# Softmax attention with queries and keys in two float32r parts, score products as pairs of row tiles, and one ring of 1024-score places

## The chip, the cores and the metric

The kernel runs on all 8 cores of one Trainium2 chip, in one launch. Each core holds the whole input and does an eighth of each layer's work; in the stage that is changed, every core computes all 16 heads for its own 512 queries against all 4096 keys. The metric is the time on the device of the slowest core, in microseconds (us).

## What is computed

The reference is a four-layer network on a 4096 x 256 input: a Taylor-feature linear attention, an FP4 feed-forward, a state-space layer, and a last layer with softmax attention and a mixture of experts. Only the softmax attention of the last layer, and the projection of its keys, values and queries, are touched:

```python
x = x + _L1_ffn_ref(_layernorm(x, axis=-1), ...)
# inside, H = 16 heads of Dh = 16 features, T = 4096 tokens:
q = (x @ Wq + bq).reshape(B, S, H, Dh)
k = (x @ Wk + bk).reshape(B, S, H, Dh)
v = (x @ Wv + bv).reshape(B, S, H, Dh)
scores = jnp.einsum('bqhd,bkhd->bhqk', q, k) / jnp.sqrt(jnp.float32(Dh))
attn = jax.nn.softmax(scores, axis=-1)
ctx = jnp.einsum('bhqk,bkhd->bqhd', attn, v).reshape(B, S, D)
```

## The kernel before, in words

`project_keys_values` (from L1610) goes over 8 blocks of 512 tokens and one block of the core's own queries. Per block: TensorE transposes the normalised input and multiplies it by the weights, each product as three float32r products (`multiply`, L98 to L100). ScalarE moves the keys out of PSUM twice, as float32 (`rest`, L1781) and as the first bfloat16 part (L1783). VectorE subtracts (L1691) and casts the second part (L1692), GpSimd makes the third (L1666), and SyncE writes the three parts to DRAM (L1654). VectorE also moves the values (L1698) and gathers the core's own tokens (`select_own`, `norm_own`); the queries' transposes wait for `norm_own` (L1683).

`softmax_attention` (from L1833) loads each head's stack: 6 slots of 16 rows for the products of parts that matter (96 rows), and 3 rows for the negated row maximum in three parts (99 rows). All of a head's 4096 keys stand in the columns of `kst`, its 512 queries in those of `qst`. SyncE's queue loads a head's stack by 12 DMAs (L1902, L1904), three heads ahead, and writes each head's maxima by 3 DMAs (L1910).

The softmax needs the row maximum before the exponential. So each head's scores are computed twice: first with queries on the partitions for the maxima (`item("max")`, 32 products of 128 x 512 per head, L2008, each reduced by VectorE, L1953, into `pm`), and 11 steps later with keys on the partitions for the exponentials (`scores`, L2030). A head has 8 steps of 512 keys. The hand-written list `steps` gives each step four maxima products of a later head, beside two halves of scores (`sc`, 2 x 1024 columns, two products each) and, at the end of the step, the value products of the step before (`values(t - 1)`, L2040: four tiles of 32 columns side by side in the array, float32). TensorE's order in a plain step is: 2 maxima, half 0 (2 products), 1 maximum, half 1 (2 products), 1 maximum, `values(t - 1)`.

ScalarE does the exponentials, 1024 columns at a time (L1943). The products for maxima go through `ring`, three places of one PSUM bank, and each waits until the place was read three items before (`ring_free`). In the same ring go `turn` (transpose of the maxima, L2013, which VectorE splits into three bfloat16 parts, L1964 to L1967) and `fold` (four products that sum the four column groups of `acc`, L2017, then the division by VectorE, L1971 and L1973). `leave` (L1979) is VectorE's copy of `acc` to `ub`, once per head. `first` holds the work before step 0: all maxima of head 0, its `turn` and 12 maxima of head 1. The last 11 of the 128 steps have no maxima.

## Time and profile before

| | before |
|---|---|
| median of 3 runs | 1971.3 us (1968.09 to 1971.94) |
| the profiled execution | 1970.97 us |
| its span, slowest core (cores 0 to 7: 1958.9 to 1969.2) | 1969.2 us |
| TensorE matmul busy | 1741.4 us (88%) |
| VectorE busy | 1603.4 us (81%) |
| ScalarE busy | 881.4 us (45%) |
| GpSimd busy | 436.1 us (22%) |
| projection of keys, values, queries | about 1397 to 1480 us |
| maxima ahead of the first step | 1480 to 1509.6 us |
| the 128 softmax steps | 1509.6 to 1897.8 us |

Busy time is the time in which the engine executes an instruction; a matmul's recorded time holds its way through the array, so that matmuls overlap and their starts tell more than their durations. The profile's timeline gives the start, the time and the engine of each instruction, runs of the same instruction merged with their count; in brackets stands idle time before it and what released it. Groups of instructions by line give the count, the busy time and the mean of one. The table of stretches gives each engine's busy time between two moments, and the granted TensorE clock as a share of 2.4 GHz.

### The profile page before, as it was taken

To read this page: it belongs to the slowest core of one execution; us is meant where nothing else is said; L and a number is where in the kernel's file an instruction comes from. 1 tells how busy PE (TensorE), PEld (TensorE's weight loads), DVE (VectorE), ACT (ScalarE), POOL (GpSimd) and SP (SyncE) were. 2 spreads that over 40 slices of the span, in tenths; PEclk is the share of its full clock that TensorE was granted. 3 is DMA by queue.
4 is the path that set the end of the run, shared out by engine and by line. 5 is a ranking of instruction groups with operands and counts; after the bars stand their busy time and mean duration, and the time that the engine had idled before them with its cause. 6 is when DMAs were issued, how large, how long until landed. Compare 5 with 4: busy or idle time off the path is not lost. (4 is left out here: it accounts for less than half of the span.)

```text
span 1969.2 us, 51939 instructions; the slowest of 8 cores (1958.9 to 1969.2 us)
## 1 busy us (share of the span) xinstructions
PE 1741.4 (88%) x22300; PEld 1249.3 (63%) x22300; DVE 1603.4 (81%) x2879; ACT 881.4 (45%) x1386; POOL 436.1 (22%) x375
## 2 busy tenths in 40 slices
PE   6999999999999998678787799997668999999977
PEld 4777788878787787568777777776651333333323
DVE  6988888888887876799999757777778888888826
ACT  5444444444444442322222265552542666666651
POOL 2000000000000000487878524542332000000000
PEclk9999999999999999798999999998785999999988
DMA  4000000000000000300000000000145222112000
GB/s 142 3 3 14 16 13 15 14 14 13 13 6 3 3 3 3 92 1 1 1 1 1 11 9 1 1 1 0 41 120 118 37 37 37 37 37 37 1 0 11
DMA packets 34963, 44.90 MB, mean 23 GB/s; under 512 B 6824, under 2 KB 32304, under 8 KB 33200
## 3 DMA queue, kind: packets, MB, share of 16 engines
q1 hardware_dynamic: 34448, 40.75, 8.2%
q8 instruction: 178, 2.92, 0.6%
q10 hardware_dynamic: 288, 0.84, 0.2%
q14 instruction: 49, 0.40, 0.1%
HBM read 31.56 MB, written 9.96 MB: 21 GB/s over the span
## 5 line engine op out<-in xcount | busy, mean ns | idle before, releaser
L1953 DVE TENSOR_REDUCE soft_pm<-soft_ring 128x1 f32<-128x512 f32 x512 | 318.0, 680 | 40.7 <-PE soft_ring L2008 40.3
L1943 ACT ACTIVATE soft_pk<-soft_sc 128x1024 f32<-128x1024 f32 x256 | 248.3, 1021 | 169.0 <-PE soft_sc L2030 168.9
L535 ACT ACTIVATE tay_pk<-tay_sc 128x1024 f32<-128x1024 f32 x64 | 65.7, 1027 | 270.5 <-PE tay_ob L107 268.8
L2008 PE MATMUL soft_ring<-soft_k,soft_q 96*128 96x512 bf16 x384 | 137.8, 395 | 4.1 <-DVE soft_pm L1953 3.9
L2040 PE MATMUL soft_acc<-soft_pk,x_V 128*32 128x512 f32 x1024 | 137.2, 608 | 0.4 <-ACT soft_pk L1943 0.4
L527 ACT ACTIVATE tay_qaT<-tay_ring 128x512 f32<-128x512 f32 x128 | 74.8, 601 | 103.4 <-PE tay_ring L610 103.4
L2030 PE MATMUL soft_sc<-soft_q,soft_k 99*128 99x512 bf16 x384 | 113.6, 379 | 0.3
L98 PE MATMUL ffn_y<-f_wdT_high,ffn_hqT_high 128*128 128x256 f32 x192 | 67.5, 351 | 47.6 <-DVE ffn_hqT_rest L1025 47.0
L743 POOL TENSOR_TENSOR tay_piece<-tay_piece,tay_inv 128x256 f32<-128x256 f32 (+1 forms) x18 | 11.0, 610 | 418.3 <-DVE tay_inv L739 418.3
L353 DVE TENSOR_TENSOR tay_qbT_own_rest<-tay_qbT,tay_qbT_own_high 32x512 fp32r<-32x512 f32 x128 | 87.4, 683 | 17.4 <-ACT tay_qbT_own_high L514 16.0
L2008 PEld LDWEIGHTS soft_ring<-soft_k,soft_q 96*128 96x128 bf16 x384 | 32.9, 100 | 100.2 <-DVE soft_pm L1953 70.9
L107 PE MATMUL tay_jn<-tay_vt,tay_ka 128*32 128x65 f32 x3968 | 79.3, 221 | 16.7 <-DVE tay_S L428 6.8
L2187 POOL MEMSET moe_before<- 128x64 f32 x1 | 0.2, 156 | 417.6 <-POOLq L2074 417.6
L107 PEld LDWEIGHTS tay_jn<-tay_vt,tay_ka 128*32 128x32 f32 x3968 | 66.5, 110 | 34.2 <-issue 24.7
L1095 ACT ACTIVATE ffn_hqT_high<-ffn_h 128x512 fp32r<-128x512 f32 x32 | 19.1, 598 | 143.1 <-PE ffn_h L1147 143.1
L610 PE MATMUL tay_ring<-all_ident,tay_qa 128*128 128x128 f32 x512 | 81.2, 281 | 1.0 <-DVE tay_qa L388 0.4
L1582 POOL TENSOR_TENSOR ssm_yT_rest<-ssm_y,ssm_yT_high 128x512 fp32r<-128x512 f32 x32 | 51.9, 1646 | 131.9 <-ACT ssm_yT_high L1418 131.9
L107 PE MATMUL tay_ob<-tay_S,tay_qaT 128*32 128x65 f32 x3968 | 71.0, 220 | 10.1 <-issue 10.1
L98 PEld LDWEIGHTS ffn_y<-f_wdT_high,ffn_hqT_high 128*128 128x128 f32 x192 | 42.0, 219 | 59.3 <-DVE ffn_hqT_rest L1025 53.5
L395 DVE SCALAR_TENSOR_TENSOR tay_pk<-tay_pk,tay_mask 128x1024 f32<-128x1024 f32 x64 | 77.8, 1216 | 0.0
L98 PE MATMUL tay_ring<-tay_wo_high,tay_yT_high 128*128 128x256 f32 x256 | 74.8, 292 | 1.5 <-DVE tay_yT_rest L366 1.5
L514 ACT ACTIVATE tay_qbT_own_high<-tay_ring 32x512 fp32r<-32x512 f32 x128 | 74.9, 586 | 2.4
(467 smaller groups left out, 5230.3 us busy)
## 6 DMA issues: line engine op xcount, KB each, us to landing
soft_k<-k SPq DMA_DIRECT2D x72, 128.0 KB, 3.7
k<-pj_parts SPq DMA_DIRECT2D x16, 384.0 KB, 3.4
x_X<-in_x SPq DMA_DIRECT2D x3, 1024.0 KB, 16.6
quantized<-tay_piece SPq DMA_DIRECT2D x18, 128.0 KB, 1.9
ffn_quant<-quantized SPq DMA_DIRECT2D x6, 384.0 KB, 7.4
x_k<-k SPq DMA_DIRECT2D x18, 128.0 KB, 3.6
x_we<-in_We SPq DMA_DIRECT2D x2, 1024.0 KB
soft_q<-q SPq DMA_DIRECT2D x93, 16.0 KB, 3.4
```

The lines of the kernel that those rows point to most:

```text
L98: pe.matmul(out, a_high, b_high, start=start, stop=False)
L107: last = pe.matmul(out[c:c + Q], lhsT[:, c:c + Q], rhs, start=start, stop=stop, skip_group_check=True)
L353: last = dve.tensor_tensor(qbT_own.rest[r, :, i, :], qbT[n % 2][r, :, :], qbT_own.high[r, :, i, :].bitcast(F32), ALU.subtract)
L395: dve.scalar_tensor_tensor(p, p, 1.0, mask[:, :].unsqueeze(1).to_broadcast([P, HALF, P]), ALU.add, ALU.mult).then_inc(masked, 1)
L514: act.activation(qbT_own.high[r, :, i, :], new[r, :, :], ACT.Copy).then_inc(q_part if i < G - 1 else q_moved, 1)
L527: act.activation(qaT[n % 2][:, part * G:part * G + G, :], ring[:, BANK["a", n, part], :].rearrange("p (j t) -> p j t", t=P), ACT.Copy).the ...
L610: last = pe.transpose(to[:, j * P:j * P + P], qa[:, part * G + j, :], g.ident[:, :])
L1943: act.activation(pk[:, t % 2, 2 * half:2 * half + 2, :], sc[:, half, :, :], ACT.Exp).then_inc(exp_done, 1)
L1953: dve.tensor_reduce(pm[:, qt, kb:kb + 1], ring[:, bank, :], axis=AX.X, op=ALU.max).then_inc(ring_free, 1)
L2008: pe.matmul(ring[:, bank, :], qst[i][0:KS, qt * P:qt * P + P], kst[i][0:KS, kb * BLK:kb * BLK + BLK], start=True, stop=True).then_inc(ring ...
L2030: last = pe.matmul(sc[:, half, e, :], kst[h % SLOTS][:, kt * P:kt * P + P], qst[h % SLOTS][:, :], start=True, stop=True)
L2040: last = pe.matmul(acc[CG * j:CG * j + CG, :], g.V[:, s * TPB + j, h, :], pk[:, t % 2, j, :], start=s == 0, stop=s == STEPS - 1, skip_grou ...
```

## The change

Queries and keys are kept in two float32r parts in place of three bfloat16 parts, so there are 3 products of parts (48 rows) and 2 rows for the maximum (50 rows). The keys stand in two halves of 2048: the first half of the tokens on partitions 0 to 49, the second on partitions 64 to 113, with the queries on both. A product over 512 queries or keys becomes a pair of products on 64 rows of the array each, which write two neighbouring PSUM banks.

In the projection, VectorE makes the second part with one subtraction (no cast), GpSimd makes none, and the parts are written as float32.

`sc` and `ring` become one `ring` of three places of 1024 columns (two banks). Maxima and scores take its places in turn; each waits for the item three before it, be it read by VectorE (`max_done`) or by ScalarE (`exp_done`). VectorE reduces 1024 scores by one instruction, 16 per head. `turn` and `fold` go to a bank of their own (`aux`). TensorE's order in a plain step is: maximum pair, half 0 (a pair), maximum pair, half 1 (a pair), then `turn` or `fold` where there is one, then `values(t - 1)`. The fold is made of 16 products of 32 columns. The copy of `acc` (`leave`) moves from VectorE to ScalarE. The maxima are split into two parts (two VectorE instructions in place of four) and written by 4 DMAs in place of 3. The rows of ones are written by 8 DMAs of SyncE's queue, after the load of head 1's stack, in place of 4 memsets of GpSimd. A head's stack is loaded by 12 DMAs as before.

```diff
-NP = 3
-QSLOT = (0, 0, 1, 1, 0, 2)
-KSLOT = (0, 1, 0, 1, 2, 0)
+NP = 2
+QSLOT = (0, 0, 1)
+KSLOT = (0, 1, 0)
+ROW_TILES = 2
+HALF_ROWS = P // ROW_TILES
+HALF_T = T // ROW_TILES
...
-                for b in range(NB + 1):
-                    for m in range(KD):
-                        pool.wait_ge(second_ready, b * KD + m + 1)
-                        pool.tensor_tensor(parts[b % PARTS][:, m, 2, :], rest[b % 2][:, m, :],
-                                           parts[b % PARTS][:, m, 1, :], ALU.subtract).then_inc(parts_ready, 1)
...
-                        c.done(dve.tensor_tensor(r[:, m, :], r[:, m, :], p[:, m, 0, :], ALU.subtract))
-                        dve.tensor_copy(p[:, m, 1, :], r[:, m, :]).then_inc(second_ready, 1)
+                        dve.tensor_tensor(p[:, m, 1, :], r[:, m, :], p[:, m, 0, :].bitcast(F32), ALU.subtract
+                                          ).then_inc(parts_ready, 1)
...
-    steps = [[] for _ in range(H * STEPS)]
+    maxima = [[] for _ in range(H * STEPS)]
+    small = [[] for _ in range(H * STEPS)]
...
+    STEP_ORDER = []
+    for t in range(H * STEPS):
+        m = maxima[t]
+        STEP_ORDER.append(m[0:1] + [("sc", t, 0)] + m[1:2] + [("sc", t, 1)] + m[2:] + small[t])
+    ORDER = first + [item for items in STEP_ORDER for item in items]
+    RING = [item for item in ORDER if item[0] in ("max", "sc")]
+    SLOT = {item: r % 3 for r, item in enumerate(RING)}
+    BEFORE = {item: RING[r - 3] for r, item in enumerate(RING) if r >= 3}
...
-        sc = st.ps("sc", [P, 2, 2, BLK])
-        ring = st.ps("ring", [P, 3, BLK])
+        ring = st.ps("ring", [P, 3, ROW_TILES, BLK])
         acc = st.ps("acc", [P, BLK])
+        aux = st.ps("aux", [P, BLK])
...
                 first_queries(sp, 0)
                 sp.wait_ge(stack_in[0], 16 * LOADS)
-                for h in range(1, SLOTS - 1):
+                load(1)
+                sp.wait_ge(ones_done, 1)
+                for t in kst:
+                    for half in range(ROW_TILES):
+                        row = half * HALF_ROWS + KS
+                        sp.dma_start(t[row:row + NP, :].bitcast(F32), ones).then_inc(ones_in, 16)
+                for h in range(2, SLOTS - 1):
                     load(h)
...
+                def leave(h):
+                    act.wait_ge(pv_done, (h + 1) * STEPS)
+                    if h >= 2:
+                        act.wait_ge(fold_ready, h - 1)
+                    act.activation(ub[h % 2][:, :], acc[:, :], ACT.Copy).then_inc(u_ready, 1)
...
+                def slot(item):
+                    if item in BEFORE:
+                        kind, *where = BEFORE[item]
+                        if kind == "max":
+                            pe.wait_ge(max_done, NTH_MAX[BEFORE[item]] + 1)
+                        else:
+                            pe.wait_ge(exp_done, 2 * where[0] + where[1] + 1)
+                    return ring[:, SLOT[item], :, :]
...
+                def maximum(h, qt, kb):
+                    to, i = slot(("max", h, qt, kb)), h % SLOTS
+                    if (qt, kb) == (0, 0):
+                        pe.wait_ge(stack_in[i], 16 * LOADS * (h // SLOTS + 1))
+                    for r, rows in enumerate(ROWS):
+                        last = pe.matmul(to[:, r, :], qst[i][rows, qt * P:qt * P + P],
+                                         kst[i][rows, kb * BLK:kb * BLK + BLK], start=True, stop=True)
+                    last.then_inc(max_ready, 1)
+                def scores(t, half):
+                    to, (h, s) = slot(("sc", t, half)), divmod(t, STEPS)
+                    if s == 0 and half == 0:
+                        pe.wait_ge(m_in[h % 2], 16 * MASKS * (h // 2 + 1))
+                    key = (2 * s + half) * P
+                    for r, rows in enumerate(ALL_ROWS):
+                        last = pe.matmul(to[:, r, :], kst[h % SLOTS][rows, key:key + P], qst[h % SLOTS][rows, :],
+                                         start=True, stop=True)
+                    last.then_inc(sc_ready, 1)
...
+                    for j in range(TPB):
+                        for c in range(0, P, Q):
+                            last = pe.matmul(aux[c:c + Q, j * CG:j * CG + CG], ub[h % 2][:, j * P + c:j * P + c + Q],
                                              fold[:, :], start=j == 0, stop=True, skip_group_check=True)
...
+                for t, items in enumerate(STEP_ORDER):
+                    for kind, *where in items:
+                        DO[kind](*where)
+                    if t:
+                        values(t - 1)
```

## Rows read from the trace of the kernel before

**Rows 1.** Busy time in stretches: us, busy us of each engine (instructions), granted clock, DMA.
```profile
1509.00:1519.00 10.00, 9.44 (x26) 2.73 (x27) 5.90 (x10) 4.10 (x4) 0.00 (x0) 0.50 0.17 36
...
1600.00:1700.00 100.00, 96.96 (x558) 31.54 (x551) 88.65 (x163) 62.92 (x65) 0.00 (x0) 1.00 0.20 36
```

**Rows 2.** One line's instructions: count, min/median/max ns, first and last start us.
```profile
L1953 DVE TENSOR_REDUCE soft_pm<-soft_ring x512: 669/679/693, 1480.6 to 1871.4; 128x1 f32<-128x512 f32 x171
```

**Rows 3.** Timeline of a plain step: start us, us, engine, line, operation, count [idle before].
```profile
1604.59 0.60 PE L2008 MATMUL soft_ring<-soft_k,soft_q 96*128 96x512 bf16 x2
...
1606.12 0.38 PE L2008 MATMUL soft_ring<-soft_k,soft_q 96*128 96x512 bf16 x1
1606.42 0.16 PEld L2040 LDWEIGHTS soft_acc<-soft_pk,x_V 128*32 128x32 f32 x8 [0.42 <-issue]
1606.42 1.06 PE L2040 MATMUL soft_acc<-soft_pk,x_V 128*32 128x512 f32 x8
...
1607.42 0.61 PE L2008 MATMUL soft_ring<-soft_k,soft_q 96*128 96x512 bf16 x2
...
1607.85 2.48 DVE L1953 TENSOR_REDUCE soft_pm<-soft_ring 128x1 f32<-128x512 f32 x4 [0.36 <-PE soft_ring L2008]
```

**Rows 4.** Timeline of a stretch in which TensorE waits for a free place.
```profile
1602.54 4.96 DVE L1953 TENSOR_REDUCE soft_pm<-soft_ring 128x1 f32<-128x512 f32 x8
...
1603.26 0.10 PEld L2008 LDWEIGHTS soft_ring<-soft_k,soft_q 96*128 96x128 bf16 x1 [0.73 <-DVE soft_pm L1953]
...
1603.59 1.06 PE L2040 MATMUL soft_acc<-soft_pk,x_V 128*32 128x512 f32 x8
```

**Rows 5.** Timeline, float32r products of the first layer, which shows f32 for them.
```profile
62.32 0.48 PE L98 MATMUL tay_sc<-tay_qbT_own_high,tay_kbT_high 128*128 128x512 f32 x1
...
62.64 0.40 PE L99 MATMUL tay_sc<-tay_qbT_own_rest,tay_kbT_high 128*128 128x512 f32 x1
...
62.87 0.40 PE L100 MATMUL tay_sc<-tay_qbT_own_high,tay_kbT_rest 128*128 128x512 f32 x1
```

**Rows 6.** Timeline of VectorE in a block of the projection.
```profile
1441.94 1.21 DVE L1717 TENSOR_TENSOR pj_xnT_rest<-pj_t,pj_xnT_high 128x1024 fp32r<-128x1024 f32 x1
1443.07 0.67 DVE L1691 TENSOR_TENSOR pj_rest<-pj_rest,pj_parts 128x512 f32<-128x512 f32 x1
...
1446.05 1.41 DVE L1698 TENSOR_TENSOR x_V<-pj_v,x_bv 128x256 f32<-128x256 f32 x4
...
1448.83 1.21 DVE L1717 TENSOR_TENSOR pj_xnT_rest<-pj_t,pj_xnT_high 128x1024 fp32r<-128x1024 f32 x1
```

**Rows 7.** Groups by line (count | busy us, mean ns | idle): column-tiled float32 products.
```profile
L107 PE MATMUL tay_ob<-tay_vt,tay_pk 128*32 128x65 f32 x4096 | 73.3, 223 | 0.7 <-issue 0.7
```

**Rows 8.** Timeline around the end of the projection and the first maxima, several engines.
```profile
1453.76 1.67 PE L1803 MATMUL pj_t<-all_ident,x_U 128*128 128x128 f32 x8 [3.84 <-DVE x_U L1683]
...
1468.43 1.15 POOL L1666 TENSOR_TENSOR pj_parts<-pj_rest,pj_parts 128x512 bf16<-128x512 f32 x1 [1.09 <-DVE pj_parts L1692]
...
1476.64 1.26 SPq L1891 DMA_DIRECT2D soft_q<-q  x3
...
1499.83 0.43 SPq L2128 DMA_DIRECT2D x_g<-in_g  x1
1501.76 2.01 SPq L1910 DMA_DIRECT2D soft_q<-soft_m  x3
...
1509.56 1.03 PE L2030 MATMUL soft_sc<-soft_q,x_k 99*128 99x512 bf16 x2 [0.59 <-DMA soft_q<-soft_m]
```

**Rows 9.** Timeline of a value product at the lower clock, and what follows.
```profile
1515.65 1.94 PE L2040 MATMUL soft_acc<-soft_pk,x_V 128*32 128x512 f32 x8
...
1517.52 1.03 PE L2008 MATMUL soft_ring<-soft_k,soft_q 96*128 96x512 bf16 x2
```

**Rows 10.** Timeline of ScalarE in the last 11 steps, which have no maxima.
```profile
1888.57 3.90 ACT L1943 ACTIVATE soft_pk<-soft_sc 128x1024 f32<-128x1024 f32 x4 [0.27 <-PE soft_sc L2030]
```

**Rows 11.** Busy time in a stretch of the feed-forward layer, columns as in Rows 1.
```profile
900.00:1000.00 100.00, 83.09 (x518) 77.38 (x517) 95.88 (x194) 27.26 (x63) 79.92 (x66) 0.93 0.00 1
```

More of the change, by code:

```diff
@@ L1851, in softmax_attention @@
             s = h * STEPS - LEAD + u * STEPS // MAXIMA
-            (first if s < 0 else steps[s]).append(("max", h, u // NB, u % NB))
+            (first if s < 0 else maxima[s]).append(("max", h, u // PAIRS, u % PAIRS))
         s = (h + 1) * STEPS - LEAD
-        (first if s < 0 else steps[s]).insert(0 if s >= 0 else len(first), ("turn", h))
+        (first if s < 0 else small[s]).append(("turn", h))
         if h > 0:
-            steps[h * STEPS + 2].insert(0, ("fold", h - 1))
-    after = [("fold", H - 1)]
+            small[h * STEPS + 2].append(("fold", h - 1))
@@ L1859, in softmax_attention @@
+    AUX = [item for item in ORDER if item[0] in ("turn", "fold")] + [("fold", H - 1)]
+    AUX_BEFORE = {item: AUX[r - 1] for r, item in enumerate(AUX) if r >= 1}
     with Scope(nc, "soft") as st:
-        kst = [g.first_keys] + [st.sb(f"k{i}", [KA, T], BF16) for i in range(1, SLOTS)]
-        qst = [st.sb(f"q{i}", [KA, BLK], BF16) for i in range(SLOTS)]
+        kst = [g.first_keys] + [st.sb(f"k{i}", [P, HALF_T], F32R) for i in range(1, SLOTS)]
+        qst = [st.sb(f"q{i}", [P, BLK], F32R) for i in range(SLOTS)]
@@ L1925, in _ @@
             def _(pool):
+                pool.memset(ones, 1.0).then_inc(ones_done, 1)
                 done = Chain(pool, const_done).done
[L1927 to L1928 removed]
                 done(pool.memset(fold[:, :], 0.0))
@@ L2021, in scores @@
-                def scores(t, half):
-                    h, s = t // STEPS, t % STEPS
-                    if s == 0 and half == 0:
-                        pe.wait_ge(m_in[h % 2], 16 * NP * (h // 2 + 1))
-                    k = 2 * t + half
-                    if k >= 2:
-                        pe.wait_ge(exp_done, k - 1)
-                    for e in range(2):
-                        kt = s * TPB + 2 * half + e
-                        last = pe.matmul(sc[:, half, e, :], kst[h % SLOTS][:, kt * P:kt * P + P],
-                                         qst[h % SLOTS][:, :], start=True, stop=True)
-                    last.then_inc(sc_ready, 1)
+                def slot(item):
[6 more added lines that the diff above has]
+                    return ring[:, SLOT[item], :, :]
@@ L2039, in values @@
                     for j in range(TPB):
-                        last = pe.matmul(acc[CG * j:CG * j + CG, :], g.V[:, s * TPB + j, h, :], pk[:, t % 2, j, :],
+                        half, r = divmod(j, ROW_TILES)
+                        tile = 2 * s + half + r * (NT // ROW_TILES)
+                        last = pe.matmul(acc[CG * j:CG * j + CG, :], g.V[:, tile, h, :], pk[:, t % 2, j, :],
                                          start=s == 0, stop=s == STEPS - 1, skip_group_check=True)
                     last.then_inc(pv_done, 1)
-                r = 0
-                for it in first:
-                    item(r, it)
-                    r += 1
+                DO = {"max": maximum, "sc": scores, "turn": turn, "fold": fold_tiles}
+                for kind, *where in first:
+                    DO[kind](*where)
                 pe.wait_ge(const_done, NCONST)
-                for t, items in enumerate(steps):
-                    spread = (items[0:2], items[2:3], items[3:])
-                    for part, work in zip(spread, (lambda: scores(t, 0), lambda: scores(t, 1),
-                                                   lambda: values(t - 1) if t else None)):
-                        for it in part:
-                            item(r, it)
-                            r += 1
-                        work()
+                pe.wait_ge(ones_in, 16 * ROW_TILES * SLOTS)
+                for t, items in enumerate(STEP_ORDER):
+                    for kind, *where in items:
+                        DO[kind](*where)
+                    if t:
+                        values(t - 1)
                 values(H * STEPS - 1)
-                for it in after:
-                    item(r, it)
-                    r += 1
+                fold_tiles(H - 1)
 def project_output(nc, g):
```

206 lines of the change are left out of this document (95 added, 111 removed).

## The prediction

> **What bounds the kernel now.** First the stretches. In the softmax steps TensorE has 97 us busy in 100, VectorE 89, ScalarE 63, at the full clock of 2.4 GHz [rows 1]. Busy shares don't say what waits for what, so next the timeline of a plain step [rows 3]. A step runs from one pair of maxima at 1604.59 to the next at 1607.42: 2.84 us (2.83 in this pair of rows). TensorE never stops in it. Its eight bfloat16 products of 512 columns start 0.22 us apart, from 1604.59 to 1606.12; the value products begin 0.30 later and hold it for 1.00 us (1606.42 to 1607.42). VectorE does its four maxima in 2.48 us and then waits 0.36 for TensorE. TensorE is thus the bound, with VectorE 0.36 us behind it. Over the stage, maxima run until 1871.4 [rows 2]: from the first scores at 1509.56 [rows 8], 117 steps with maxima (16 x 8 - 11) take some 362 us where 117 x 2.84 would be 332. The other 30 us are the first two steps at 1.2 GHz [rows 1, 9], some 5 us, and the ends of 15 heads, 1.6 us each.
>
> **A plain step after.** TensorE's products shrink: four pairs in place of eight products. Float32r products of 512 columns start 0.23 us apart (62.64 to 62.87), and one whose weights were not loaded ahead costs 0.32, so 0.09 us more (62.32 to 62.64) [rows 5]. Whether the two products of a pair run side by side no row shows; the nearest are the value products, where eight weight loads take 0.16 us in all and two passes of four column tiles 1.06 us, so tiles of columns load and run together [rows 3]. I take the same for tiles of rows, a pair at 0.23 us; the other end is 0.46.
> That would give TensorE 4 x 0.23 + 0.4 + 1.0 = 2.3 us per step, and VectorE two reductions of 1024, 1.13 us apart (1441.94 to 1443.07), 2.26 us [rows 6]. Neither is what sets the step, since the order of the ring decides. Four items a step go through three places: half 1 of step t takes the place of the first maximum pair of the same step, so it waits until VectorE has reduced it. Queued behind that wait on TensorE are the value products, and behind these the next step's first maximum pair, for which VectorE waits. This is a closed chain:
> - maximum pair starts, until VectorE starts on it: 0.43 (1607.42 to 1607.85) [rows 3], plus 0.09 of weight load and 0.01 for float32r [rows 5]: 0.53;
> - reduction of 1024: 1.21, the duration of a 1024-column VectorE operation that reads PSUM [rows 6]; at 512 a reduction takes 0.68 [rows 2], as do operations like L1691 [rows 6];
> - release of TensorE: 0.04. The first reduction of 1602.54 ends at 1603.22, the load starts at 1603.26 [rows 4];
> - half 1, until the value products start: 0.30 [rows 3] plus 0.09 and 0.03 [rows 5]: 0.42;
> - value products until the next first pair: 1.00 [rows 3].
> Sum 3.20 us against 2.84: +0.36, times 117 = +42 us. TensorE is faster and has to stand still for 0.8 us of each step. The other waits don't come last: the second maximum pair waits for an exponential that ended before it, ScalarE works 1.9 of 3.2 us, VectorE 2.3.
>
> **Ends of heads.** `turn` has a finished maximum in front of it (its maxima ended a step ago) and costs a small product and a change of tiling, 0.4. `fold`: 32 passes at 73.3/4096 = 0.018 us [rows 7] are 0.6, in place of 1 us before. Both stand in the chain, between half 1 and the values. The copy to `ub`, now on ScalarE after half 0's exponential, delays the first values of a head by 0.1. VectorE's small operations fit into its slack of 0.9. Together 1.0 to 1.1 against 1.6: 15 x -0.6 = -9 us. At 1.2 GHz a step is 4.6 us: 0.77 + 1.21 + 0.04 + 0.67 + 1.87, the last from [rows 9], the others by one more array time of 0.21 to 0.25. Two steps there instead of 5.2: -1 to -2.
>
> **The projection.** Between its reading of the inputs' rest and the values VectorE needs 2.98 us for the splits (1443.07 to 1446.05) [rows 6]; two subtractions take 1.3. Before the queries' turn VectorE is the bound, and `norm_own` makes TensorE idle 3.84 us, after which it ran slow (1.67 us for eight transposes) [rows 8]. TensorE's own work per block is 12 products of 512 at 0.23, 24 of 256 at half that and eight transposes (0.8), 6.5 us, against VectorE's 6.9 (1441.94 to 1448.83) [rows 6], so of 1.7 us per block only 0.4 counts, but the 3.84 nearly all: some -5. At the end a cast (0.4) and GpSimd's 1.15 us [rows 8] go: -2. Against it, 8 bytes are written per value in place of 6, hidden but for the last parts. Sum -7, between -3 and -10.
>
> **Until the first scores.** 22 reductions of 1.13 are 25 us where 44 took 28. But the maxima must reach the queries, and SyncE's queue is full ahead of them: the loads of two heads, then the experts' weights until 1500.26, then the masks at 1501.76; the first scores waited for them at 1509.56 [rows 8]. Eight DMAs of ones at 0.46 each push the masks to 1504, the fourth mask adds 0.6. So +2.5, between -2 and +5.
>
> **The last 11 steps.** ScalarE did four halves in 3.90 + 0.27 [rows 10]; with three places it needs no pause and follows at 0.92 each. 5.5 x 0.5 = -2.6, and a `turn` and a `fold` no longer stop it: -4.
>
> **The clock.** TensorE's recorded busy time per step would be 2.4 of 3.2 us, 74%. Where it was 83% busy, in the feed-forward, the granted clock was 0.93 of the full one [rows 11], so 14% of the time was at 1.2 GHz. At 97% it was 1.00 [rows 1]. The nearest row is 83%. In 14% of the time steps of 4.6 instead of 3.2 lose 30%: 4.2% of 374 us = +16. Ends: 0, and the rival below.
>
> **Sum.** +42 - 9 - 2 - 7 + 2.5 - 4 + 16 = +38.5 us on a span of 1969.2. The profiled execution took 1970.97 and the median is 1971.3, so I add it to the median: 2010 us.
>
> TensorE: Matmul & The Clock Gate, of the Trainium skill, in its Part 3 (Measured speedup vs the span model) has four row tiles of 512 columns at 3.07 times the rate of one. By that an estimate for a pair is 1.3 times a single product; with two pairs in the chain, 2 x 0.07 x 117 = +16 us more. No row here has row tiles.
>
> **Rivals.**
> *The pair runs one after the other.* Then each pair in the chain adds 0.23: +0.46 x 117 = +54, 2064 us (2045 to 2080). For: no row shows row tiles in float32r. Against: column tiles overlap. This is also the case in which the change doesn't do what it says. Chance 0.10.
> *The clock stays low.* TensorE stood at 0.50 during the maxima ahead of the steps, though it was nearly all the time recorded as busy, and in 1509 to 1519 still [rows 1]. If it stays at 1.2 GHz for half the steps or all: +1.4 x 117 = +164 at most, so 2060 to 2160. Chance 0.12.
> *The weights' load is covered.* If both first pairs find their weights loaded, the step is 3.02: -21; if the clock also holds, -16. 2010 - 37 = 1973, range 1963 to 1985. For: the next product's load usually runs beside a product. Against: at 1604.59, behind the values, and at 1603.26, behind a wait, it was not loaded ahead [rows 3, 4]. Chance 0.15.
> *Only reading PSUM sets the step, and the change is faster.* If TensorE can start the value products while half 1 waits for its place, the chain breaks, VectorE is the bound and a step is 2.30: 117 x 0.54 = -63 in place of +42, the clock aside: 1971 - 63 - 9 - 2 - 7 + 2.5 - 4 = 1889 (1880 to 1910). It decides as soon as the values start before the first reduction has ended. Against: at 1603.26 TensorE waited for a place and the ready value products started behind it, at 1603.59 [rows 4]. Chance 0.08.
> TensorEngine Tiling (Array Packing), of the Trainium skill, says under PSUM Bottleneck that tiling speeds up TensorE and not the emptying of PSUM; that rule alone leads to this rival's step.
>
> **How the numbers follow.** Forecast 0.55 (own range 1988 to 2030), serial pairs 0.10, low clock 0.12, covered loads 0.15, reading alone 0.08. A measurement tells 0.2%, about 4 us. Faster: 0.08 and a third of the covered loads, 0.13. Same: nearly half of the covered loads, 0.07. Slower 0.80. The range goes from the lower part of the covered loads, 1967, to the serial pair, 2065; it leaves out reading alone and most of the low clock.
>
> **What would show it.** In the timeline of a plain step: value products that start 0.4 us behind a half whose load waited for `soft_pm`, steps of 3.2 us, VectorE idle some 0.9 us per step, released by TensorE. The start of a pair's second product within 0.02 us of the first tells tiles from serial. The stretches give the clock. Value products that start ahead of a waiting half, or steps under 3.0 us, would prove me wrong.

## The result, and the profile after

Each kernel was run four times, and one run of each, far slower (2060.3 and 2046.8 us), is left out here, as such runs are below; in that run of the changed kernel the cores of one die had a granted clock of 0.89 to 0.91, the others 0.95. The changed kernel takes 1998.2 to 2002.7 us (mean 1999.9), the kernel before 1968.1 to 1971.9 (mean 1970.4): a ratio of 1.0149, with a 95% interval of 1.0123 to 1.0175, so 29 us slower. The profiled execution took 2002.66 us. Page of the changed kernel, its span and busy times:

```profile
span 2000.9 us, 52402 instructions; the slowest of 8 cores (1983.2 to 2000.9 us)
...
PE 1668.8 (83%) x22684; PEld 1240.3 (62%) x22684; DVE 1555.8 (78%) x2557; ACT 901.3 (45%) x1402; POOL 400.2 (20%) x354
```

TensorE's busy time fell and the span rose: the engine that was the bound now stands still. To see where, I cut each core's timeline at the same instructions and took the mean over the eight cores, here in us:

| stretch | before | after | difference | predicted |
|---|---|---|---|---|
| ahead of the projection | 1393.9 | 1396.5 | +2.6 | 0 |
| projection, from its first transposes to the stage's first load | 79.9 | 73.3 | -6.6 | -7 |
| from there to the first scores | 33.5 | 38.7 | +5.2 | +2.5 |
| first scores to the end of the last reduction | 360.5 | 390.9 | +30.4 | +31, and +16 for the clock |
| from there to the end of the last values | 25.7 | 23.7 | -2.0 | -4 |
| the rest | 70.3 | 70.0 | -0.3 | 0 |

The fourth stretch, called the main stretch below, holds the loss. The plain step of the changed kernel, timeline, answering [rows 3]:

```profile
1644.10 1.02 ACT L1969 ACTIVATE soft_pk<-soft_ring 128x1024 f32<-128x1024 f32 x1 [0.57 <-PE soft_ring L2044]
...
1645.19 0.49 PE L2034 MATMUL soft_ring<-soft_k,soft_q 48*128 48x512 f32 x2
...
1645.52 0.40 PE L2044 MATMUL soft_ring<-soft_q,x_k 50*128 50x512 f32 x2
...
1645.73 2.35 DVE L1980 TENSOR_REDUCE soft_pm<-soft_ring 128x1 f32<-128x1024 f32 x2 [0.59 <-PE soft_ring L2034]
1645.76 0.41 PE L2034 MATMUL soft_ring<-soft_k,soft_q 48*128 48x512 f32 x2
...
1647.01 0.19 PEld L2044 LDWEIGHTS soft_ring<-soft_q,x_k 50*128 50x128 f32 x2 [1.29 <-DVE soft_pm L1980]
1647.01 0.50 PE L2044 MATMUL soft_ring<-soft_q,x_k 50*128 50x512 f32 x2 [0.85 <-DVE soft_pm L1980]
...
1647.44 1.06 PE L2070 MATMUL soft_acc<-soft_pk,x_V 128*32 128x512 f32 x8
...
1648.43 0.19 PEld L2034 LDWEIGHTS soft_ring<-soft_k,soft_q 48*128 48x128 f32 x2 [0.84 <-issue]
1648.43 0.51 PE L2034 MATMUL soft_ring<-soft_k,soft_q 48*128 48x512 f32 x2
...
1648.98 1.23 DVE L1980 TENSOR_REDUCE soft_pm<-soft_ring 128x1 f32<-128x1024 f32 x1 [0.90 <-PE soft_ring L2034]
```

Follow the chain: the first maximum pair starts at 1645.19; VectorE begins on it at 1645.73; half 1 is released at 1647.01, after TensorE has stood 0.85 us; the value products queued behind it start at 1647.44; the next pair at 1648.43, and VectorE, idle for 0.90 us, waits for exactly that. The exponentials that these value products read had ended at 1645.12 (ScalarE's line at 1644.10), so the products were ready and waited only for their turn. The step is 3.24 us, where [rows 3] had 2.83. In [rows 3] TensorE never stopped; now both engines stop for each other in every step. Two more things stand in these lines. A pair is one row of two products 0.49 us long, and a single float32r product took 0.48 [rows 5]: they run together. The second product of a pair starts 3 ns behind the first (median of the pairs from 1600 to 1700 us, and never over 15 ns). And pairs whose weights are loaded ahead start 0.24 us apart (1645.52 to 1645.76).

The reductions, as instructions of one line (answering [rows 2]), and who was waited for and who waited, of the half scores' line:

```profile
L1980 DVE TENSOR_REDUCE soft_pm<-soft_ring x256: 1212/1217/1226, 1479.1 to 1905.9; 128x1 f32<-128x1024 f32 x128
```

```profile
its engine sat idle before it (us, times) until:
  DVE soft_pm L1980: 234.0, 219
```

The second view counts the waits of matmuls and of weight loads both, so its 234 is no measure of the stall. The matmuls of that line alone waited 84.9 us for VectorE, 102 times.

Stretches of the changed kernel, columns as in [rows 1]: the first maxima, the first scores, and plain steps.

```profile
1480.00:1514.00 34.00, 15.46 (x41) 5.82 (x41) 26.06 (x26) 0.00 (x0) 0.00 (x0) 0.50 0.78 162
1514.00:1530.00 16.00, 14.07 (x54) 4.87 (x54) 8.29 (x7) 8.08 (x8) 0.00 (x0) 0.50 0.16 29
1600.00:1700.00 100.00, 74.07 (x612) 26.50 (x612) 74.69 (x81) 63.63 (x65) 0.00 (x0) 1.00 0.24 39
```

TensorE is busy 74 us in 100 in place of 97 [rows 1], and its granted clock is 1.00, the level of 2.4 GHz, all the same. The +16 us that I had set down for the clock isn't there. The 1.2 GHz of the first maxima lasts into the steps longer than before. On the slowest core it had ended 9.5 us after the first scores and now ends 22 us after them, at 1536.7; over the eight cores the mean goes from 5.2 us (3.6 to 9.6) to 16.2 (7.9 to 26.9).

The transposes behind `norm_own`, and the way to the first scores, answering [rows 8], timeline:

```profile
1454.89 1.31 PE L1801 MATMUL pj_t<-all_ident,x_U 128*128 128x128 f32 x8 [1.59 <-DVE x_U L1679]
...
1474.60 1.26 SPq L1901 DMA_DIRECT2D soft_q<-q  x3
...
1504.35 0.54 SPq L2153 DMA_DIRECT2D x_g<-in_g  x1
1504.93 4.37 SPq L1925 DMA_DIRECT2D soft_q<-soft_m  x4
...
1514.46 0.80 PE L2044 MATMUL soft_ring<-soft_q,x_k 50*128 50x512 f32 x2 [10.18 <-DMA soft_q<-soft_m]
```

TensorE waits 1.59 us for `norm_own` in place of 3.84. The masks are issued at 1504.93, right behind the experts' loads, and take 4.37 us to issue in place of 2.01; the first scores wait 10.18 us on them. At the other end, ScalarE in the last steps, against [rows 10]:

```profile
1907.98 8.38 ACT L1969 ACTIVATE soft_pk<-soft_ring 128x1024 f32<-128x1024 f32 x9 [0.41 <-PE soft_ring L2044]
```

Nine halves follow one another at 8.38 / 9 = 0.93 us.

### The profile page after: what moved, and what is told of

The parts are those of the page before. It is cut to its first block and busy times, and to the rows that moved or that the text cites. A ratio compares the mean times of both kernels' runs of the same rounds, so it can differ in the third digit from the quotient of the medians.

```text
span 2000.9 us, 52402 instructions; the slowest of 8 cores (1983.2 to 2000.9 us)
## 1 busy us (share of the span) xinstructions
PE 1668.8 (83%) x22684; PEld 1240.3 (62%) x22684; DVE 1555.8 (78%) x2557; ACT 901.3 (45%) x1402; POOL 400.2 (20%) x354
## 3 DMA queue, kind: packets, MB, share of 16 engines
q8 instruction: 181, 2.97, 0.6%
## 5 line engine op out<-in xcount | busy, mean ns | idle before, releaser
L1980 DVE TENSOR_REDUCE soft_pm<-soft_ring 128x1 f32<-128x1024 f32 x256 | 300.8, 1220 | 123.8 <-PE soft_ring L2034 123.6
L1969 ACT ACTIVATE soft_pk<-soft_ring 128x1024 f32<-128x1024 f32 x256 | 260.2, 1027 | 185.1 <-PE soft_ring L2044 184.0
L2044 PE MATMUL soft_ring<-soft_q,soft_k 50*128 50x512 f32 x384 | 84.3, 445 | 72.5 <-DVE soft_pm L1980 63.1
L2044 PEld LDWEIGHTS soft_ring<-soft_q,soft_k 50*128 50x128 f32 x384 | 35.2, 185 | 118.8 <-DVE soft_pm L1980 109.6
L2034 PEld LDWEIGHTS soft_ring<-soft_k,soft_q 48*128 48x128 f32 x384 | 38.2, 196 | 88.8 <-issue 55.6
L2034 PE MATMUL soft_ring<-soft_k,soft_q 48*128 48x512 f32 x384 | 90.5, 470 | 1.8 <-DVE soft_pm L1980 1.6
```

Of the source, the lines that this page charges most:

```text
L1969: act.activation(pk[:, t % 2, 2 * half:2 * half + 2, :], ring[:, SLOT["sc", t, half], :, :], ACT.Exp).then_inc(exp_done, 1)
L1980: dve.tensor_reduce(pm[h % 2][:, qt, kb:kb + 1], ring[:, SLOT["max", h, qt, kb], :, :], axis=AX.XY, op=ALU.max).then_inc(max_done, 1)
L2034: last = pe.matmul(to[:, r, :], qst[i][rows, qt * P:qt * P + P], kst[i][rows, kb * BLK:kb * BLK + BLK], start=True, stop=True)
L2044: last = pe.matmul(to[:, r, :], kst[h % SLOTS][rows, key:key + P], qst[h % SLOTS][rows, :], start=True, stop=True)
```

## The experiments

All are edits of the changed kernel. Their stretches, means over eight cores as above, in us; a ratio is to the kernel before, measured with it. Where no ratio stands, only one time was used: 2005.3 us (e2), 1939.1 (e3), 1994.1 (e8) and 1998.7 (e11). The kernel before took 1971 to 1974 us beside e1 to e4, but 1971 to 1992 beside e5 to e8 and 1968 to 1992 beside e9 to e11. So ratios of different groups compare less well than the stretches do.

| run | projection | to first scores | main | last | rest | ratio and 95% interval |
|---|---|---|---|---|---|---|
| changed kernel | 73.3 | 38.7 | 390.9 | 23.7 | 70.0 | 1.0149 (1.0123 to 1.0175) |
| e1, values early, odd steps | 73.1 | 40.2 | 355.8 | 24.1 | 69.2 | 0.9967 (0.9952 to 0.9982) |
| e2, values early, all steps | 72.9 | 38.3 | 400.1 | 24.3 | 69.1 | |
| e3, half the reduction | 72.9 | 38.8 | 333.7 | 24.2 | 69.4 | |
| e4, experts' loads later | 73.0 | 29.7 | 391.6 | 23.7 | 70.2 | 1.0102 (1.0069 to 1.0135) |
| e5, values early, even steps | 72.7 | 39.2 | 352.9 | 23.2 | 67.8 | 0.9913 (0.9880 to 0.9946) |
| e6, e4 and e5 | 72.9 | 29.8 | 354.5 | 23.4 | 68.8 | 0.9861 (0.9799 to 0.9923) |
| e7, e6 with more products | 73.9 | 32.7 | 355.5 | 23.4 | 69.9 | 0.9862 (0.9787 to 0.9938) |
| e8, e4 with more products | 72.9 | 32.6 | 391.7 | 23.9 | 69.9 | |
| e9, small items in the gap | 73.1 | 38.2 | 384.1 | 24.2 | 71.0 | 1.0138 (1.0056 to 1.0219) |
| e10, e6 and e9, later fold | 73.1 | 29.7 | 354.6 | 24.0 | 69.8 | 0.9892 (0.9855 to 0.9929) |
| e11, cast back in the projection | 73.4 | 38.4 | 391.8 | 24.0 | 69.9 | |

**e1: the value products leave the chain in every second step.** If a closed chain through half 1 and the values sets the step, then values issued ahead of half 1 fill the stall and the two steps shrink; if only the emptying of PSUM or the products do, nothing changes.

```diff
                 for t, items in enumerate(STEP_ORDER):
+                    early = maxima[t] and t > 0 and t % 2 == 1
                     for kind, *where in items:
+                        if early and (kind, *where) == ("sc", t, 1):
+                            values(t - 1)
                         DO[kind](*where)
-                    if t:
+                    if t and not early:
                         values(t - 1)
```

> In every second step with maxima the value products are issued before half 1 instead of behind it; nothing else moves. Closed chain through the ring (a first maximum pair, its reduction, half 1, values, the next first pair): in such a step the values run beside the reduction, and the step is set by VectorE's two reductions, 2 x 1.14 = 2.3 us; the other steps stay at 3.24 us. Mean 2.76 us, 117 x 0.48 = 56 us less than the changed kernel: about 1944 us, below the kernel before too. Rival, TensorE's own work and the changes of tiling set the step: no change, the same products in another order, 2000 us. Rival, reading PSUM alone sets it: it would already be at 2.3 us a step, no change.

Measured: the main stretch fell by 35 us. TensorE in two plain steps of e1, and then the step with a head's copy, timeline:

```profile
1732.85 0.50 PE L2034 MATMUL soft_ring<-soft_k,soft_q 48*128 48x512 f32 x2
...
1733.73 1.07 PE L2070 MATMUL soft_acc<-soft_pk,x_V 128*32 128x512 f32 x8
1734.73 0.50 PE L2044 MATMUL soft_ring<-soft_q,x_k 50*128 50x512 f32 x2
...
1736.35 0.50 PE L2034 MATMUL soft_ring<-soft_k,soft_q 48*128 48x512 f32 x2
...
1737.35 1.07 PE L2070 MATMUL soft_acc<-soft_pk,x_V 128*32 128x512 f32 x8
1738.35 0.50 PE L2034 MATMUL soft_ring<-soft_k,soft_q 48*128 48x512 f32 x2
...
1740.69 1.06 PE L2070 MATMUL soft_acc<-soft_pk,x_V 128*32 128x512 f32 x8 [1.37 <-ACT soft_u L1963]
```

From 1732.85 to 1738.35 two steps take 5.50 us, 2.75 each, where they took 6.49. The products and the reductions are the same as in the changed kernel, in number and in size; only their order differs. So, with reductions of this length, the order makes the loss. The expectation was 56 us. Most of the shortfall is in the last line: where the early values are the first of a head they wait 1.37 us until ScalarE has copied the sums out, and a head of eight steps takes 24.14 us, not the 22.0 of plain steps alone. (In the changed kernel the ends of a head cost 0.6 us beyond its plain steps.)

**e2: the same in every step.** `early` loses its condition on odd steps.

```diff
+                    early = maxima[t] and t > 0 and True
```

> The value products before half 1 in every step with maxima. The first chain is open in every step, but a second one closes: half 1 starts, its exponential frees the place 0.09 + 0.41 + 1.02 + 0.04 = 1.56 us later, the second maximum pair of the next step waits for that place, then come the values (0.33 + 1.08) and half 1 again: 2.97 us. So 0.27 us less per step than 3.24, 117 x 0.27 = 32 us less than the changed kernel, and clearly worse than with every second step. If only the reduction in front of half 1 mattered, it would be 2.3 us a step and over 100 us less.

Timeline of e2, and the stretch of its plain steps:

```profile
1718.92 0.50 PE L2034 MATMUL soft_ring<-x_k,soft_q 48*128 48x512 f32 x2 [0.65 <-ACT soft_pk L1969]
1719.36 1.06 PE L2070 MATMUL soft_acc<-soft_pk,x_V 128*32 128x512 f32 x8
1720.35 0.50 PE L2044 MATMUL soft_ring<-soft_q,soft_k 50*128 50x512 f32 x2
...
1721.96 0.51 PE L2034 MATMUL soft_ring<-soft_k,soft_q 48*128 48x512 f32 x2 [0.64 <-ACT soft_pk L1969]
```

```profile
1600.00:1700.00 100.00, 85.04 (x612) 29.07 (x610) 75.66 (x80) 60.28 (x63) 0.00 (x0) 0.89 0.19 31
```

A step is now 3.04 us (1718.92 to 1721.96; 2.97 was expected), and what TensorE waits for is the exponential: a second closed chain, through ScalarE, closes when the first is opened in every step. That chain is read from these waits; no run changed a term of it. At the full clock a head takes 25.33 us against 26.57, so 14.6 heads are 18 us shorter. But the granted clock fell, to 0.89 in these rows and to 0.88 over the main stretch of all cores, and that stretch came out 9 us longer: the clock took back 27 us. It is told of below.

**e3: a reduction of half the length.** Each reduction reads one of its two banks, so the maxima are those of half the keys: what the kernel leaves out is the bound that keeps every exponent at or below zero. The price of VectorE in the chain is all that changes.

```diff
-                    dve.tensor_reduce(pm[h % 2][:, qt, kb:kb + 1], ring[:, SLOT["max", h, qt, kb], :, :], axis=AX.XY,
+                    dve.tensor_reduce(pm[h % 2][:, qt, kb:kb + 1], ring[:, SLOT["max", h, qt, kb], 0:1, :], axis=AX.XY,
```

> The reduction for the maxima reads one of the two banks (512 of 1024 scores), so the maxima are those of half of the keys; all products stay. One reduction stands in the chain: a step falls by 1.22 - 0.68 = 0.54 us to 2.70, 117 x 0.54 = 63 us less than the changed kernel. If VectorE's rate of reading set the step, both reductions would count: 126 us less. If TensorE's work set it: no change. The time until the first scores stays, since the rows of maxima from SyncE's queue end it.

Timeline of e3, one plain step:

```profile
1702.64 0.50 PE L2034 MATMUL soft_ring<-soft_k,soft_q 48*128 48x512 f32 x2
...
1703.18 1.29 DVE L1980 TENSOR_REDUCE soft_pm<-soft_ring 128x1 f32<-128x512 f32 x2 [0.85 <-PE soft_ring L2034]
...
1703.92 0.50 PE L2044 MATMUL soft_ring<-soft_q,x_k 50*128 50x512 f32 x2 [0.32 <-DVE soft_pm L1980]
1704.36 1.07 PE L2070 MATMUL soft_acc<-soft_pk,x_V 128*32 128x512 f32 x8
1705.35 0.50 PE L2034 MATMUL soft_ring<-soft_k,soft_q 48*128 48x512 f32 x2
...
1705.89 0.69 DVE L1980 TENSOR_REDUCE soft_pm<-soft_ring 128x1 f32<-128x512 f32 x1 [1.42 <-PE soft_ring L2034]
```

The step is 2.71 us, 0.53 less, and one reduction is 1.22 - 0.69 = 0.53 shorter. Of the two reductions of a step, exactly one stands in the path. If the sum of VectorE's work were the bound, the step would be two times 0.53 shorter; and VectorE idles 1.42 us of it here. The main stretch fell by 57 us where 63 were expected: the step in which ScalarE copies a head's sums stays at 3.34 us.

**e4: the experts' weights behind the first masks.** SyncE issues them after head 0's masks and the next head's queries and keys.

```diff
-                g.moe.load(sp)
                 for h in range(H):
                     mask_rows(h)
                     if h + SLOTS - 1 < H:
                         load(h + SLOTS - 1)
+                    if h == 0:
+                        g.moe.load(sp)
```

> The loads of the experts' weights on SyncE's queue move behind the first head's rows of maxima and the load of head 3. The maxima of head 0 are ready at 1498.6 and their DMAs were issued at 1504.9 and landed at 1514.4. If the queue's order is the cause, they are issued at 1498.7 and landed by 1505: 35 us until the first scores become 26 to 28, so 7 to 9 us less, some 1992 us. If the landing is slow because of the traffic of the loads rather than of the queue, 1 to 3 us less.

Timeline of e4 (its lines stand one number later from here on):

```profile
1497.74 2.49 SPq L1925 DMA_DIRECT2D soft_q<-soft_m  x4
...
1503.66 0.80 PE L2045 MATMUL soft_ring<-soft_q,x_k 50*128 50x512 f32 x2 [0.24 <-DVE soft_pm L1981]
...
1505.86 1.04 SPq L2148 DMA_DIRECT2D x_we<-in_We  x2
```

The masks leave at 1497.74 and the first scores no longer wait for them but, 0.24 us, for VectorE. The 9 us come back whole, and the main stretch doesn't notice that the weights' transfer now runs in it (391.6 against 390.9). In the kernel before, the masks stood behind these loads too, but the loads had been issued by 1500.26, 1.5 us before the masks were ready, and the longer first maxima hid all but 0.59 us of the 7.8 from the masks' issue to the scores (1501.76 to 1509.56) [rows 8]. In the changed kernel the masks are ready at 1498.6, when VectorE ends their second part, and the queue is at the loads until 1504.9. The change made the masks ready earlier and the queue free later, so the wait came into the open.

**e5: e1 in the even steps.** The first values of a head then don't come early.

```diff
+                    early = maxima[t] and t > 0 and t % 2 == 0
```

> As e1, but the steps with early values are the even ones. In e1 two plain steps took 3.61 + 1.90 = 5.51 us, as the chain says, but a head took 24.14 instead of 22.0: the step with the new head's first values is an odd one, and there the early values wait for ScalarE's copy of the old head, 2.3 us after the step's start. With the even steps that one is an ordinary step. A head: 4 x 5.51 + 0.2 (turn) + 0.3 (copy) + at most 0.2 (fold) = 22.7 us against 26.57 in the changed kernel and 24.14 in e1: 14.6 x 1.4 = 21 us less than e1, 56 less than the changed kernel, about 1944. If the loss in e1 comes from the change of order as such, the same as e1, 1965.

The main stretch fell by 38 us, not 56. At the full clock a head takes 23.4 us, four short steps of 1.90 and four long ones: 3.61 in the plain pair, and 4.15, 4.07 and 4.01 in the pairs with the fold, the copy and the turn. Expected were 22.7 a head, which is 11 of the 18 us missing. 14.6 such heads are 342 us; the other 11 are the start and stretches at a lower clock. Every core had these, 17 to 34 us of them after the start, and a head with one of them takes 24.84 us or more. On the slowest core:

```profile
1600.00:1700.00 100.00, 89.25 (x640) 30.01 (x636) 77.90 (x84) 65.98 (x68) 0.00 (x0) 0.91 0.24 41
```

**e6: e4 and e5 together**, the edits shown above.

> e5 and e4 together. The two lie in different stretches (the steps; the time until the first scores), so they add up: 9 us below e5, about 1935, some 36 us (1.8%) below the kernel before. If the loads of the experts' weights, now beside the first steps, delay the stacks of the next heads, part of the 9 us comes back there.

They add up: 29.8 us to the first scores, 354.5 in the main stretch. At 0.9861 of the kernel before (0.9799 to 0.9923) it is faster than both kernels. Its four times, 1952.2 to 1957.7 us, lie below every one of the kernel before, though against the quickest of these (1967.7) by 0.5 to 0.8% and not 1.4. e7 and e10 can't be told from it: their intervals overlap its own. Its plain steps:

```profile
1600.00:1700.00 100.00, 88.35 (x672) 30.15 (x670) 83.42 (x88) 71.13 (x73) 0.00 (x0) 0.98 0.28 47
```

**e7 and e8: more work for TensorE ahead of the steps.** After each of the first maxima stand two products whose result nobody reads, in e6 (e7) and in e4 (e8). If the low clock at the start came of TensorE's pauses among the first maxima, it should rise earlier.

```diff
                 for kind, *where in first:
                     DO[kind](*where)
+                    if kind == "max":
+                        for _ in range(2):
+                            pe.matmul(acc[:, :], qst[0][ROWS[0], 0:P], kst[0][ROWS[0], 0:BLK], start=True, stop=True)
```

> e6, and after each maximum pair ahead of the steps TensorE does two further products of 512 columns whose result nobody reads (they write the bank of acc before its first use). TensorE stands at 1.2 GHz there and until some 15 us into the steps, where two steps take 4.7 instead of 3.25 each. If more work ahead raises the clock, the steps begin at 2.4 GHz, 3 x 1.45 = 4 us less; at 1.2 GHz a pair and two products take 1.3 us against a reduction's 1.13, so up to 0.17 x 22 = 4 us more until the clock has risen. Net -4 to +1. If the clock does not follow this work, +4.

> e4 (the order of the changed kernel, the experts' loads later) with the same further products ahead of the steps as e7. The main stretch, first scores to last reduction, was 391 us; with the clock raised before the first scores it is 4 to 7 us shorter; if not, the same. It also shows whether the granted clock stays at 1.00 over the plain steps of 3.25 us when it has been raised before.

Stretches of e8, the first maxima and plain steps:

```profile
1480.00:1500.00 20.00, 19.32 (x61) 14.19 (x61) 18.55 (x19) 0.00 (x0) 0.00 (x0) 0.50 0.54 83
1600.00:1700.00 100.00, 74.46 (x588) 26.66 (x586) 74.18 (x79) 62.92 (x63) 0.00 (x0) 1.00 0.22 37
```

TensorE is recorded busy 19.32 us of 20, in place of 15.46 of 34, and the granted clock stays at 0.50, the level of 1.2 GHz. Both runs lose 2.9 us ahead of the first scores and gain nothing in the main stretch (391.7 against 391.6, and 355.5 against 354.5). What keeps the clock low there stays open; pauses alone don't. In the kernel before, too, TensorE was at 0.50 with 27.01 us busy in the 29 from 1480 to 1509.

**e9: turn and fold in the gap.** They move ahead of half 1, to where TensorE stands still anyway.

```diff
-        STEP_ORDER.append(m[0:1] + [("sc", t, 0)] + m[1:2] + [("sc", t, 1)] + m[2:] + small[t])
+        STEP_ORDER.append(m[0:1] + [("sc", t, 0)] + m[1:2] + small[t] + [("sc", t, 1)] + m[2:])
```

> The changed kernel, with turn and fold issued between the second maximum pair and half 1, where TensorE waits 0.84 us for VectorE, instead of between half 1 and the values. If the chain maximum, reduction, half 1, values, next maximum sets the step, both are out of it: a step with turn falls from 3.45 to 3.25 and one with fold from 3.52 to 3.25, 15 x 0.47 = 7 us less than the changed kernel, 1994 us. If TensorE's work counts, they cost the same in either place: no change.

Timeline of e9, a step with a fold:

```profile
1712.81 0.50 PE L2034 MATMUL soft_ring<-x_k,soft_q 48*128 48x512 f32 x2
...
1713.71 0.46 PE L2058 MATMUL soft_aux<-soft_fold,soft_u 128*32 128x32 f32 x32
1714.63 0.50 PE L2044 MATMUL soft_ring<-soft_q,soft_k 50*128 50x512 f32 x2 [0.46 <-DVE soft_pm L1980]
...
1716.06 0.50 PE L2034 MATMUL soft_ring<-x_k,soft_q 48*128 48x512 f32 x2
```

The step with the fold is 3.25 us, as long as a plain one: the fold takes from the stall (0.46 left of 0.85). The main stretch gave 6.8 us. The whole time can't show it: its times ran from 1990 to 2012 us, and the part ahead of the projection alone differed by 21 us between the cores of the profiled execution.

**e10: all moves together**, e6 with e9's order and the fold one step later.

```diff
-            small[h * STEPS + 2].append(("fold", h - 1))
+            small[h * STEPS + 3].append(("fold", h - 1))
```

> e6 (even steps with early values, experts' loads later) with turn and fold in the gap, and fold one step later, so that both lie in an ordinary step. In e5 the pairs of steps with fold, copy and turn took 4.15, 4.07 and 4.01 us at 2.4 GHz against 3.61. Two of the three fall away or shrink: 0.5 + 0.4 per head, 15 x 0.9 = 13 us less than e6, about 1943. If they cost the same there, 1956.

A miss: 354.6 us in the main stretch, as in e6. At the full clock a head did get shorter, 23.05 against 23.43 us, 14.6 x 0.38 = 5.6 us; it was taken back by stretches at a lower clock. Four of the cores were granted 0.81 for some 100 us and have 358 us. The other four have 351, no less than the best cores of e5 (351) and e6 (351.5): after the start they stood at 1.2 GHz for 27 to 31 us, where those had 17. The plain steps of the slowest core, fuller than any other run's:

```profile
1600.00:1700.00 100.00, 90.20 (x705) 30.56 (x704) 83.00 (x90) 70.45 (x72) 0.00 (x0) 0.97 0.24 41
```

**e11: the second part again by a subtraction and a cast.** In the projection VectorE gets back the work that the change took from it.

```diff
-                        dve.tensor_tensor(p[:, m, 1, :], r[:, m, :], p[:, m, 0, :].bitcast(F32), ALU.subtract
-                                          ).then_inc(parts_ready, 1)
+                        c.done(dve.tensor_tensor(r[:, m, :], r[:, m, :], p[:, m, 0, :].bitcast(F32), ALU.subtract))
+                        dve.tensor_copy(p[:, m, 1, :], r[:, m, :]).then_inc(parts_ready, 1)
```

> The changed kernel with VectorE's second instruction per split back in the projection (subtract into rest, then a copy to the part), without GpSimd's. If what was won there (73.3 us from the first transposes to the end in place of 79.9) is that VectorE, the bound at 6.9 us a block, falls below TensorE's 6.5, then with 0.8 us a block back it is at 6.1, still below: 1 to 2 us of the 6.6 come back. If the time goes with VectorE's work, 8 x 0.8 = 6 us come back.

VectorE in e11, timeline, and then in the changed kernel:

```profile
1437.97 0.69 DVE L1688 TENSOR_TENSOR pj_rest<-pj_rest,pj_parts 128x512 f32<-128x512 f32 x1 [0.29 <-ACT pj_parts L1780]
1438.70 0.43 DVE L1689 CAST pj_parts<-pj_rest 128x512 fp32r<-128x512 f32 x1
```

```profile
1438.88 0.69 DVE L1686 TENSOR_TENSOR pj_parts<-pj_rest,pj_parts 128x512 fp32r<-128x512 f32 x1 [0.75 <-ACT pj_parts L1778]
```

The casts only shrink VectorE's pause here (0.75 to 0.29 us), and a plain block takes 6.52 us in both. So VectorE isn't a plain block's bound. The block with `norm_own` is another matter: 8.72 us from transposes to transposes, in place of 8.26 (10.55 in the kernel before), so some 0.5 of the 6.6 us does hang on the casts. The whole stretch doesn't show it (73.4 against 73.3), since its last part, from TensorE's end to the first load, differs by 2 us between the cores of either run. What each of the other things left out (the third part's subtraction, GpSimd's work) is worth was not tried.

## Why the prediction came out as it did

**The plain step: the chain was right, term by term.**

| term | predicted | measured |
|---|---|---|
| first pair to VectorE | 0.53 | 0.54 |
| reduction | 1.21 | 1.22 |
| release | 0.04 | 0.05 |
| half 1 to the values | 0.42 | 0.43 |
| values to the next pair | 1.00 | 1.00 |
| step | 3.20 | 3.24 |

Against 2.84 it is +0.405 on the mean, 117 x 0.405 = +47, where I had +42. e3 shows that one reduction is in the chain, and e1 that the values behind half 1 are. The other terms are read from the trace and were not changed one by one.

**The step that failed: the clock, "+16".** I took the row at 83% busy [rows 11] as the nearest to 74% and carried its granted clock of 0.93 over. The plain steps have 1.00. The reading fails beyond this one number. Over the whole main stretch, as means of eight cores, the granted clock was 0.98 with TensorE recorded busy 75% of the time (changed kernel), 0.88 at 84% (e2), 0.98 at 86% (e1), 0.99 at 87% (e3), 0.96 at 89% (e5), and 0.99 at 97% (the kernel before). Recorded busy share does not order them. A single core's 100 us say less: e5 and e6 have the same steps, and their slowest cores show 0.91 and 0.98. The share is also in part an effect: at 1.2 GHz the same products are recorded longer, the value products 1.94 us [rows 9] in place of 1.06 [rows 3]. The feed-forward's row was of other products in another pattern and was no neighbour. Which feature of the work does set the clock these runs don't settle.

**The ends of heads, mis-sized on both sides: -19, not -9.** A head of eight steps takes 24.64 us before and 26.57 after. Before, the extra over eight plain steps is 24.64 - 8 x 2.84 = 1.92, where I had taken 1.6 from what was left of the stretch after 5 us for the slow start; 14.6 heads of 24.64 leave next to nothing for that start. After, it is 26.57 - 8 x 3.245 = 0.61, where I had 1.0 to 1.1: the turn's step is 3.45, the copy's 3.34, the fold's 3.52. I had priced the turn at 0.4 and the fold at 0.6 in the chain; the turn costs 0.2 and the fold, its 32 passes 0.46 us long in e9's rows, 0.3. With 117 / 8 = 14.6 heads it is 14.6 x (0.61 - 1.92) = -19.

**The start: +2, not -2.** I counted two steps at 1.2 GHz, as before. The low clock lasts 16.2 us into the steps instead of 5.2 (means of the cores), and beside the 14.6 heads 2.3 us are left of the stretch. Main stretch together: +47 - 19 + 2 = +30, the measured +30.4; predicted without the clock, +42 - 9 - 2 = +31. The ends of heads missed by 10 us one way, the plain step and the start by 5 and 4 the other. That the sum agrees is in part luck.

**Until the first scores: +5.2, not +2.5**, just over the upper end I gave. The mask issues were seen (1504 predicted, 1504.93 measured) and the fourth mask too, but the four took 4.37 us to issue, not 2.6. And the cover was shorter than I took: TensorE was through with its first maxima 10.18 us before the masks had landed, in the kernel before 0.59. e4 shows that the whole wait hung on the experts' loads ahead of the masks.

**The projection: -7 predicted, -6.6 measured**, but not by my terms, so the agreement is in part luck. I had taken 6.9 us as VectorE's time for every block before the queries' turn, from one pair of lines [rows 6]. By the starts of the transposes, three blocks of the kernel before are 6.52 us apart already, and only the next two 6.67 and 6.90; after the change all five are 6.52. (TensorE's terms as I wrote them add up to 6.3, not to 6.5.) So the plain blocks give 0.5 us. The block with `norm_own` gives 2.3: of its idle 3.84 only 2.25 went, since 1.59 is left. The stretch from the last transposes to TensorE's end gives 1.4 (11.1 to 9.7 us), and from there to the first load 2.5 (11.6 to 9.1), where I had put 2 for the cast and GpSimd's part. **The last steps: -2.0, not -4:** ScalarE does run without pauses at 0.93 there. What holds the rest up wasn't tried; in the trace the values wait 1.51 us once for ScalarE's copy of a head's sums. **The rest of the difference** (+2.6 ahead of the projection) is in code that wasn't touched, in a part that differs by 8 to 12 us between the cores of one execution.

**Sum.** Predicted +38.5, of it +16 for the clock: without that term +22.5. Measured +29.4, by the mean spans of the cores; the 7 us between are 2.7 to the first scores, 2.0 at the last steps and 2.6 ahead of the projection, less some tenths.

**The rivals.** *Serial pairs*: out. A pair lasts 0.49 us, and pairs start 0.24 us apart. My estimate from TensorE: Matmul & The Clock Gate, of the Trainium skill, Part 3 (Measured speedup vs the span model) would have had a pair last 1.3 single products; the trace doesn't agree for two tiles of 48 to 50 rows, since 0.24 is one product's time [rows 5]. *The clock stays low*: only until 8 to 27 us into the steps. *Covered loads*: out, half 1's load starts at its release, and the values come 0.43 later. *Reading alone*: out as the course of this kernel, as the values stayed queued behind half 1; but e1 shows that it was the right question, since with the values ahead two steps went to 5.50. TensorEngine Tiling (Array Packing), of the Trainium skill, PSUM Bottleneck, has the emptying of PSUM as what may bind once TensorE is faster; here it did so as one reduction in a chain (e3: -0.53 per step for -1.06 of VectorE's work), not as VectorE's total.

## What to carry to other kernels

When a ring of buffers is shared by consumers on two engines, write down for every item which item's place it takes, whether that one is done by then, and what is queued behind the wait on the same engine; a closed loop through two engines then shows itself, and its terms can be added to 0.05 us. Fewer and faster products bring nothing to the part of the step in which their engine only waits. The remedy is order, not speed: moving the value products ahead of the waiting half in every second step brought the main stretch from 390.9 us to 355.8 (e1) and 352.9 (e5), below the 360.5 of the kernel before, and in every step it closed another loop and ran into a lower clock (e2). And a duration read from one place of a trace, as the 6.9 us of a block or the clock of one stretch, has to be read at several before it is carried to all.

## What the runs showed of the hardware that was not expected

- Two float32r products in two tiles of 48 and 50 rows cost one product's time: rows of two products 0.49 to 0.50 us long, pairs 0.24 us apart where the weights are loaded ahead and 0.33 where they are not (1645.19 to 1645.52).
- Products behind a weight load that waits do not pass it: the ready values stood behind half 1 while TensorE idled 0.85 us, in every plain step.
- The granted clock differed with the order of the same products: 1.00 in the changed kernel and 0.89 in e2, with 612 products in the same 100 us in both; over the main stretch the cores had 0.97 to 0.99 and 0.87 to 0.89.
- TensorE can be recorded busy 19.32 us of 20 and stay at 1.2 GHz (e8), and so it was in e7 for 22.32 us of 23.
- Four small DMAs took 4.37 us to issue behind the experts' loads and 2.49 us ahead of them (e4).
